# A 64-row score product made a 128-row product with a zero-padded copy of the keys' low part

## The diff under test

The low part of the rotary keys is kept twice for each of the two buffers, each copy with its data in one half of the rows and zeros in the other. The zeros are written once, at the start of `attend`, by VectorE; TensorE waits for them once. Each load of keys has six transfers in place of five: the whole low tile is replaced by its two halves, each into its own copy. The 64-row product reads 128 rows of both operands; the rows of `qr` that hold the queries' low part meet zeros.

```diff
-        kr = [[mem.sb(f"kr{i}_{s}", [P, L], F32R) for s in HI_LO] for i in range(2)]
+        kr = [mem.sb(f"kr{i}_hi", [P, L], F32R) for i in range(2)]
+        kr_lo = [[mem.sb(f"kr{i}_lo{h}", [P, L], F32R) for h in range(2)] for i in range(2)]
...
-        QC_IN, KEYS_IN, RAW_IN = 2 * 16, 5 * 16, 4 * 16
+        QC_IN, KEYS_IN, RAW_IN = 2 * 16, 6 * 16, 4 * 16
...
-                    sp.dma_start(kr[odd][s][:].bitcast(F32), krT[s][b]).then_inc(keys_in[odd], 16)
+                sp.dma_start(kr[odd][:].bitcast(F32), krT[0][b]).then_inc(keys_in[odd], 16)
+                for h in range(2):
+                    sp.dma_start(kr_lo[odd][h][half(h), :].bitcast(F32), krT[1][b][half(h), :]).then_inc(keys_in[odd], 16)
...
-                pe.matmul(out, rotary[:, cols], kr[odd][0][:], start=False, stop=False)
-                high = half(h % 2)
-                pe.matmul(out, rotary[high, cols], kr[odd][1][high, :], start=False, stop=True).then_inc(s_ok, 1)
+                pe.matmul(out, rotary[:, cols], kr[odd][:], start=False, stop=False)
+                pe.matmul(out, rotary[:, cols], kr_lo[odd][h % 2][:], start=False, stop=True).then_inc(s_ok, 1)
...
             pe.wait_ge(consts_in, 48)
+            pe.wait_ge(kr_zero, 1)
...
+            for i in range(2):
+                for h in range(2):
+                    o = dve.memset(kr_lo[i][h][half(1 - h), :].bitcast(F32), 0.0)
+            o.then_inc(kr_zero, 1)
             dve.sem_inc(proj_done, PB)
```

More of the change, by code:

```diff
@@ L493, in attend @@
         o_ps, = mem.bank("weighed")
-        consts_in = mem.sem("consts_in")
+        consts_in, kr_zero = mem.sem("consts_in"), mem.sem("kr_zero")
         qc_in, keys_in = ([mem.sem(f"{n}{i}_in") for i in range(2)] for n in ("qc", "keys"))
```

## The program it belongs to

```python
q_nope = (q_c @ W_uq)...            # 16 heads, 128 wide
q_rope = _rope(q_c @ W_qr)          # 16 heads, 64 wide
k_nope = (kv_c @ W_uk)...           # 16 heads, 128 wide
k_rope = _rope(kv_c @ W_kr)         # one for all heads, 64 wide
scores = (einsum('bhqd,bkhd->bhqk', q_nope, k_nope)
          + einsum('bhqr,bkr->bhqk', q_rope, k_rope)) * scale
```

## The kernel as it stood

| what | value |
|---|---|
| median time | 7086.44 us |
| the profiled execution, its span | 7087.6 us |
| TensorE busy, whole span | 6791.9 us, 96% |
| attention, 600 to 1100 us: TensorE busy | 488.98 of 500 us |
| the same stretch: VectorE busy | 375.25 us |
| the same stretch: ScalarE, GpSimd busy | 279.44, 141.22 us |
| the same stretch: granted TensorE clock | 1.00 |
| `scores` by `kr_lo`, 64x512, 512 times | mean 494 ns |
| `scores` by `kr_hi`, 128x512, 512 times | mean 390 ns |
| `turn` (a transpose), 128x128, 2064 times | mean 280 ns |

### Profiler output for the unedited kernel

One profiled execution on the slowest core, in us unless ns is written; L12 is line 12 of the kernel. 1 busy time (PEld: TensorE's weight loads), 2 busy tenths in 40 slices (PEclk: granted clock), 3 DMA queues, 4 the chain that ended last, 5 costly groups with the idle time before them and its releaser, 6 DMA issues.

```text
span 7087.6 us, 126293 instructions
## 1 busy us (share of the span) xinstructions
PE 6791.9 (96%) x33628; PEld 5780.4 (82%) x33629; DVE 3785.7 (53%) x6626; ACT 2574.5 (36%) x4490; POOL 2802.3 (40%) x2655
## 2 busy tenths in 40 slices
PE   4989999999999989999699999999999999999999
PEld 4867777777777768888699999999999999999998
DVE  7657777777777763444444344444344343444442
ACT  2345555555555552222223233232233232332221
POOL 8122223232222312333444445444545454554443
PEclk8999999999999999999899999999999999999999
DMA  3652322323223233333345555455455454555453
GB/s 136 216 188 88 115 94 104 115 82 115 99 100 115 81 122 107 109 111 104 113 110 128 111 131 136 105 125 115 109 131 131 109 131 109 131 135 131 108 119 72
DMA packets 563462, 831.25 MB, mean 117 GB/s; under 512 B 218304, under 2 KB 364353, under 8 KB 563266
## 3 DMA queue, kind: packets, MB, share of 16 engines
q1 hardware_dynamic: 292450, 537.33, 21.9%
q0 software_dynamic: 110016, 292.17, 19.4%
q10 hardware_dynamic: 160928, 0.91, 1.3%
HBM read 589.49 MB, written 250.09 MB: 118 GB/s over the span
## 4 chain that ended last, share of the span: by engine, by line
PE 43%; DMA 2%; DVE 2%; issue 2%; ACTq 1%; ACT 1%; DVEq 0%; SPq 0%; POOL 0%; POOLq 0%
PE d_gate L60 5%; PE d_gate L62 5%; PE d_gate L61 5%; PE d_up L61 4%; PE d_up L62 4%; PE d_up L60 4%; PE d_yps L60 4%; PE d_yps L62 4%; PE d_yps L61 4%; DMA d_raw<-in_L_ffn_down_proj 2%; PE d_hturn L1546 1%; DVE d_w_lo L67 1%; ACT d_w_hi L1461 1%; ACTq L1370 1%; DVE d_xT_lo L67 1%
## 5 line engine op out<-in xcount | busy, mean ns | idle before, releaser
L1421 POOL DMA_INDIRECT d_x<-x1n,d_rows x1088 | 1121.6, 1031 | 357.2 <-issue 318.1
L1431 POOL DMA_INDIRECT out_rows<-d_y,d_slots x272 | 469.2, 1725 | 1487.1 <-issue 850.0
L60 PE MATMUL d_gate<-d_w_hi,d_xT_hi 128*128 x2176 | 764.3, 351 | 66.7 <-DVE d_xT_lo L67 64.8
L62 PE MATMUL d_gate<-d_w_hi,d_xT_lo 128*128 x2176 | 740.3, 340 | 0.0
L61 PE MATMUL d_gate<-d_w_lo,d_xT_hi 128*128 x2176 | 740.1, 340 | 0.0
L62 PE MATMUL d_up<-d_w_hi,d_xT_lo 128*128 x2176 | 736.8, 339 | 0.0
L60 PE MATMUL d_up<-d_w_hi,d_xT_hi 128*128 x2176 | 736.8, 339 | 0.0
L61 PE MATMUL d_up<-d_w_lo,d_xT_hi 128*128 x2176 | 736.8, 339 | 0.0
L1477 ACT ACTIVATE d_xT_hi<-d_turned 128x512 fp32r<-128x512 f32 x544 | 313.8, 625 | 938.4 <-PE d_up L62 511.5
L60 PE MATMUL d_yps<-d_w_hi,d_hT_hi 128*128 x1632 | 648.1, 397 | 1.3 <-DVE d_hT_lo L67 1.3
L62 PE MATMUL d_yps<-d_w_hi,d_hT_lo 128*128 x1632 | 642.3, 394 | 0.0
(11 more groups left out here) (241 smaller groups left out, 16268.1 us busy)
## 6 DMA issues: line engine op xcount, KB each, us to landing
d_raw<-in_L_ffn_gate_proj SPq DMA_DIRECT2D x62, 768.0 KB, 5.1
d_raw<-in_L_ffn_up_proj SPq DMA_DIRECT2D x62, 768.0 KB, 5.0
d_raw<-in_L_ffn_down_proj SPq DMA_DIRECT2D x62, 768.0 KB, 6.5
outT<-b_out SPq DMA_DIRECT2D x129, 256.0 KB, 2.0
c_raw<-outT SPq DMA_DIRECT2D x128, 256.0 KB, 5.0
b_uq_raw<-in_L_xattn_W_uq SPq DMA_DIRECT2D x32, 768.0 KB, 4.5
b_qc_hi<-qcT_hi SPq DMA_DIRECT2D x32, 768.0 KB, 4.3
b_qc_lo<-qcT_lo SPq DMA_DIRECT2D x32, 768.0 KB, 5.7
```

The lines of the kernel that those rows point to most:

```text
L60: pe.matmul(out, lhsT_hi, rhs_hi, start=start, stop=False)
L62: return pe.matmul(out, lhsT_lo, rhs_hi, start=False, stop=stop)
L1421: pool.indirect_dma_start(xg[i % 2][:, n, :], None, x1n.rearrange("t (a d) -> (t a) d", a=QUARTERS), bass.IndirectOffsetOnAxis(rows[i][:, ...
L1431: pool.indirect_dma_start(out, bass.IndirectOffsetOnAxis(slots[i][:, 0:1].bitcast(U32), 0), y[i % 2][:], None, compute_op=ALU.add).then_in ...
```

## A guess before measuring

Distances between TensorE's matmul starts were taken to bound the attention. Saving 169 us less 67 us given back left 102 us, taken as 105 us for slack: 6981 us, range 6935 to 7020 us.

## Measured

The kernel now needs 2.3% less time.

| | before | after |
|---|---|---|
| median time | 7090.92 us (4 runs, 7081.53 to 7096.92) | 6929.6 us (4 runs, 6921.19 to 6933.41) |
| ratio, 95% interval | | 0.9774 (0.976 to 0.9787) |
| profiled execution, its span | 7087.6 us | 6931.8 us |
| attention, first to last matmul | 426.9 to 2616.3 us | 426.9 to 2452.9 us |
| `scores` by `kr_lo`, mean | 494 ns | 393 ns |

All of the saving lies in the attention, which is 163.4 us shorter in the profiled executions; what stands around it is 7.6 us longer there, which is within the spread of one kernel's executions. The first timeline is TensorE around one score tile of the kernel after, the counterpart of the earlier trace rows: start us, length us, then the line and the tiles.

A forecast was written before the change was run, and what follows sets the result against it.

The forecast's parts named there:

- The cause: Attention, around the 64-row product: weight loads cannot hide where the row shape switches; three distances take 1.08 us, not 0.69.
- First missed term: TensorE in attention: regular distances save 0.39 us in tiles 1 and 3, 0.27 in tiles 0 and 2; 169 us.
- Second missed term: Steps with `QR`: VectorE's chain to `kn` doesn't shrink, so 1.05 us per step returns as waiting, 67 us given back.
- waits with slack: Attention: a few waits before the change had slack or end early, so 105 us saved instead of 102.
- The way to slower: Attention: fuller array lowers TensorE's clock; 8% of 2200 us at half clock adds 176 us; chance of slower 0.02.
- The padded copies: Zeroing hides behind the loads at the start; a key load's sixth transfer is far ahead of its use.

## Review

### Why the prediction was right in its cause and too cautious in its size

The forecast was 6981 us, with a range of 6935 to 7020 us; measured were 6929.6 us. The direction and the cause were right, the size was too small by 51 us.

**The cause: a switch of the number of rows.** The forecast took the slow neighbourhood of the 64-row product for weight loads that cannot hide where the row shape switches. That holds, and it is the cause of the outcome: with the copies, zeros and transfers of the change kept and only the product put back at 64 rows, the kernel took 7083.03 us beside 7083.87 us before, so the product's rows are worth all of the 161 us. It is the switch and not the product: a second 64-row product right behind the first added 112 us, with 16 us less of waits, so about 512 times 0.25 us, close to the regular distance of 0.23 us, and not 512 times 0.42. In and out, the switches around one 64-row product cost 0.38 us of TensorE in the mean: about 0.40 us where a 128-row product follows, 0.34 us where transposes follow. The load of the 64-row weights starts only together with its product, 0.35 us after the load before has ended, and so does the load behind it, while with equal rows each load runs one product ahead. The Trainium skill, "TensorEngine Tiling (Array Packing)", Key Properties, states that changing the tiling mode, the division of the array into smaller ones, drains the engine. The traces agree in kind, by these loads that stay back; that the engine is empty at the switch they do not show, as the 64-row product starts 0.08 us before the modelled end of the one ahead of it.

**First missed term: what TensorE saves.** The forecast counted what the three distances around a 64-row product have above the regular ones: 0.39 us where a 128-row product follows, and 0.27 us where transposes follow, 256 times each, 169 us in all. The second number left out that the transposes, too, come late behind the switch: their first two stand 0.165 us apart before and 0.109 us after, and their run of eight falls from 0.85 to 0.79 us. The distances between matmul starts, added up over the attention, show 194 us. This step was mis-sized by 25 us, some 14 of them by the transposes (256 x 0.056); the rest lies in some ns at each of the other products around the switch.

**Second missed term, and the step that failed: what is given back.** The forecast said that in the steps that rotate queries (a job has four steps, one head each; steps 1 and 3 rotate), VectorE's chain from the rotation to `kn`, the keys for which TensorE waits at the start of the next step, runs without a pause and doesn't shrink, so that 67 us come back as waits. The waits grew by 30 us only, from 46.9 to 77.2 us. The start of the chain moved by 0.33 us, near the expected amount, but the chain itself also became shorter, from 9.7 to 9.0 us in step 1, and by 0.8 us in step 3. It did have pauses. These are VectorE's rows between rotation and `kn` in the kernel before, in step 1,

```profile
1012.16 1.12 DVE L811 TENSOR_TENSOR b_swapped<-b_swapped,b_sin 128x512 f32<-128x512 f32 x1
...
1015.13 0.08 DVE L826 DVE_READ_ACCUMULATOR2_ANT b_nmax<- 128x1 f32 x1
1015.31 1.29 DVE L67 TENSOR_TENSOR b_pT_lo<-b_turn,b_pT_hi 128x512 fp32r<-128x512 f32 x2
...
1016.70 0.72 DVE L834 TENSOR_SCALAR b_probs<-b_probs,b_rinv 128x512 f32<-128x512 f32 x1
```

and in the kernel after:

```profile
999.97 0.68 DVE L815 TENSOR_TENSOR b_swapped<-b_swapped,b_sin 128x512 f32<-128x512 f32 x1
...
1002.51 0.08 DVE L830 DVE_READ_ACCUMULATOR2_ANT b_nmax<- 128x1 f32 x1
1002.51 1.28 DVE L67 TENSOR_TENSOR b_pT_lo<-b_turn,b_pT_hi 128x512 fp32r<-128x512 f32 x2
...
1003.89 0.54 DVE L838 TENSOR_SCALAR b_probs<-b_probs,b_rinv 128x512 f32<-128x512 f32 x1
```

`b_pT_lo` began 0.18 us after `b_nmax` (0.20 us in the mean of step 1, 0.45 us in step 3), since it waits for ScalarE's copy of TensorE's transposes; with TensorE early, both begin together. And the multiplication (`b_swapped`) took 1.12 us and the normalisation (`b_probs` by `b_rinv`) 0.72 us beside GpSimd, 0.68 and 0.54 us after. GpSimd's split of the rotary weights, which had run beside the multiplication, was done in this job before the rotation began. First before, then after:

```profile
1011.72 1.01 POOL L605 TENSOR_TENSOR b_wqr_lo<-b_qr_raw,b_wqr_hi 128x384 fp32r<-128x384 f32 x1
```

```profile
992.69 1.02 POOL L609 TENSOR_TENSOR b_wqr_lo<-b_qr_raw,b_wqr_hi 128x384 fp32r<-128x384 f32 x1
```

Chains of this kind are only as fixed as the engines around them. Together the two terms make up the miss: the forecast saved 169 us, gave back 67 us and allowed 3 us for waits with slack, 105 us; measured are 194 us saved and 30 us given back, 164 us.

**Luck had a part in the second term.** With the 128-row product in the rotating steps (1 and 3) alone, the kernel took 7084.14 us, no gain: GpSimd's splits fell onto the rotation, the chain of step 1 grew to 10.0 us, the wait before step 2 to 2.0 us, and behind 27 of the 30 waits there TensorE's clock was 1.2 GHz for 3.4 us, which made step 2 longer by 43.4 us in all. With the product in the other steps alone the gain was 92 us, so that the rotating steps brought 69 us when the others had the change as well. With GpSimd's work moved out of step 1 the same edit of the rotating steps was worth 79 us (7066.16 to 6987.2 us). The two halves of the change do not add up, 92 and 0 us against 161, and what makes the difference is where GpSimd's work meets VectorE's. The two operations on `b_qr`, whose inputs both lie in SBUF, took 2.56 us beside GpSimd's splits and 1.40 us without them; the low part of `kn`, with one of its two inputs in PSUM, took 0.69 us beside GpSimd's longest split as well as without it. The Trainium skill, "SBUF — State Buffer", section "SBUF: two separate sides", has VectorE and GpSimd share a port pair, as an exclusive lock for the length of an instruction, where VectorE's has two inputs in SBUF and GpSimd's reads SBUF. The traces agree in kind; which of the two held the lock at a given moment they do not show.

**The way to slower.** The forecast named a lower clock from the fuller array. With the whole change the clock stayed at 1.00 from 600 to 2400 us but for one dip of 3.4 us, so full rows did not cost it. The dips came with longer waits, 27 of them in the kernel that changed only the rotating steps. That the waits cause them is argued from the match of the two in these traces: every dip at the start of a step followed a wait of 1.6 us or more, and behind the waits of 1.4 us or less there was none. But two waits of 2.0 us had no dip behind them, and no run here held the wait and took away only the dip. So the cause of the dips stays open.

**The padded copies.** The zeroing and the sixth transfer were forecast to be hidden; the kernel that keeps them with a 64-row product shows that they are (7083.03 us beside 7083.87 us).

### What to carry to other kernels

In a dense run of 128-row matmuls, give a 64-row product 128 rows, too: alone among them it cost about 0.40 us beside its own 0.23 us, and zeros in the otherwise unused half cost nothing that was measured. Where that can't be done, two 64-row products side by side share one way in and one way out. Read it from the distances between starts and from where the weight loads begin, up to the second product behind the odd one. Before a saving is written off as "comes back as a wait", look inside the chain that is waited for: pauses of 0.2 to 0.45 us and operations stretched by another engine shrink along with it, or grow, and half of an edit can then be worth nothing where the whole is worth more than the sum of its halves.

### What the runs showed of the hardware that was not expected

- A switch in the number of rows has two parts: about 0.09 us before the first product of the new shape and about 0.11 us before the second. A single odd product shows three late distances (0.32, 0.42, 0.34 us), a pair four (0.32, 0.34, 0.32, 0.34 us), against 0.23. The second part is not of the rows: behind each wait for `kn` the second product, with 128 rows as the first, came 0.33 us after it.
- Rows 0 to 63 (even heads) and rows 64 to 127 (odd heads) cost the same in the kernel before: 0.32 us into the product and 0.42 us out of it.
- TensorE fell to 1.2 GHz for 3.4 us behind waits of about 2 us although it was busy around them: 27 times in 32 jobs, 1.5 us each, with 128 rows in the rotating steps alone. Behind two waits of 2.0 us, and behind all of 1.4 us or less, it did not.
- VectorE and GpSimd stretch each other: with 128 rows in the rotating steps alone, GpSimd's split `b_uv_lo` took 2.69 us (2.38 us in the kernel before) and VectorE's addition in the rotation 1.38 us (0.69 us without GpSimd beside it). VectorE's operations with an input in PSUM kept their 0.69 us beside it.
